# Weight units in the order gate, up, projection with one scaling pass each, and the low half of h on VectorE

### Which function is being tuned?

```python
x = x + 0.5 * ffn(layernorm(x), w_gate_up, w_proj)
x = x + attention(layernorm(x), ...)          # 32 query heads, 8 key heads, rotary
x = x + 0.5 * ffn(layernorm(x), w_gate_up, w_proj)

def ffn(x, w_gate_up, w_proj):                # D = 512, hidden 2048
    gate, up = split(x @ ternary_quant(w_gate_up).T)
    h = silu(gate) * up
    return rms_norm(h) @ ternary_quant(w_proj).T

def ternary_quant(w):                         # groups of 64, bf16
    scale = clip(mean(abs(w_g)), 1e-8)
    return clip(round(w_g / scale), -1, 1) * scale
```

### What was edited?

Units are now laid out as gate, up, projection of one chunk, and a projection unit holds that chunk's 128 hidden rows for all 512 outputs. So one factor scales the whole unit, in one pass. GpSimd takes the last two steps of two units in place of four. The low part of h moves from GpSimd to VectorE in both layers. The host lays the weights out to match.

```diff
-NU = 2 * HC + DC * DC
+NU = 3 * HC
-BLOCK = DC
-BLOCK_UNITS = 3 * BLOCK
-POOL_UNITS = 4
+POOL_UNITS = 2
 def gate_up_unit(c, n):
-    return c // BLOCK * BLOCK_UNITS + 2 * (c % BLOCK) + n
-def project_units(c):
-    first = c // BLOCK * BLOCK_UNITS + 2 * BLOCK
-    return slice(first, first + DC)
+    return SLOTS_PER_CHUNK * c + n
+def project_unit(c):
+    return SLOTS_PER_CHUNK * c + 2
...
+            def hidden_low(t, c):
+                r = 2 * c + t
+                dve.wait_ge(hhis, r + 1)
+                nc.vector.tensor_tensor(h_lo[t][:, place(t, c), :], h[:, r % HB, :], h_hi[t][:, place(t, c), :],
+                                        ALU.subtract).then_inc(hlos, 1)
...
-                for i in range(BLOCK):
-                    c = u // BLOCK_UNITS * BLOCK + i
-                    part = slice(i * P, (i + 1) * P)
-                    dve.wait_ge(hidden_range.sizing, c * hidden_range.STEPS + 5)
-                    last = nc.vector.scalar_tensor_tensor(out=wt[:, u, i, :], in0=kept[:, u % 2, part],
-                                                          scalar=hidden_range.inverse[:, c:c + 1],
-                                                          in1=sgn[:, u % SIGNS, part], op0=ALU.mult, op1=ALU.mult)
-                last.then_inc(wts, 1)
+                c = u // SLOTS_PER_CHUNK
+                dve.wait_ge(hidden_range.sizing, c * hidden_range.STEPS + 5)
+                nc.vector.scalar_tensor_tensor(out=wt[:, u].rearrange("p c n -> p (c n)"), in0=kept[:, u % 2, :],
+                                               scalar=hidden_range.inverse[:, c:c + 1], in1=sgn[:, u % SIGNS, :],
+                                               op0=ALU.mult, op1=ALU.mult).then_inc(wts, 1)
...
                 hidden(0, c)
+                if c > 0:
+                    hidden_low(1, c - 1)
                 slot(first + 1)
                 slot(first + 2)
+                hidden_low(0, c)
                 hidden(1, c)
...
+            hidden_low(1, HC - 1)
...
+            pool.wait_ge(veps, 1)
+            inverse_root(rstd[:, 0, :], var_eps[:, 0, :], rstds)
             for u in range(POOL_UNITS):
-                if u < NTILE:
-                    pool.wait_ge(veps, u + 1)
-                    inverse_root(rstd[:, u, :], var_eps[:, u, :], rstds)
...
+            pool.wait_ge(veps, 2)
+            inverse_root(rstd[:, 1, :], var_eps[:, 1, :], rstds)
             for c in range(HC):
                 for t in range(NTILE):
                     r = 2 * c + t
-                    pool.wait_ge(hhis, r + 1)
-                    nc.gpsimd.tensor_tensor(h_lo[t][:, place(t, c), :], h[:, r % HB, :], h_hi[t][:, place(t, c), :],
-                                            ALU.subtract).then_inc(hlos, 1)
...
-                                            wt[:, project_units(c), c % BLOCK, :],
+                                            wt[:, project_unit(c)].rearrange("p c n -> p (c n)"),
...
-                    pe.wait_ge(wts, project_units(c).stop)
+                    pe.wait_ge(wts, project_unit(c) + 1)
...
                                                in1=gate[:, c % 2, :], op0=ALU.mult, op1=ALU.mult).then_inc(hs, 1)
+                dve.wait_ge(hhis, c + 1)
+                nc.vector.tensor_tensor(h_lo[:, c % HR, :], h[:, c % HB, :], h_hi[:, c % HR, :],
+                                        ALU.subtract).then_inc(hlos, 1)
```

More of the change, by code:

```diff
@@ L436, in gate_up_unit @@
 def gate_up_unit(c, n):
-    return c // BLOCK * BLOCK_UNITS + 2 * (c % BLOCK) + n
-def project_units(c):
-    first = c // BLOCK * BLOCK_UNITS + 2 * BLOCK
-    return slice(first, first + DC)
+    return SLOTS_PER_CHUNK * c + n
+def project_unit(c):
+    return SLOTS_PER_CHUNK * c + 2
 FACTOR_AFTER = {gate_up_unit(c, 1): c for c in range(HC)}
 def is_project(u):
-    return u % BLOCK_UNITS >= 2 * BLOCK
+    return u % SLOTS_PER_CHUNK == 2
 def first_layer(nc, units, squares, square, neg_half, wt, rows, xn, src, ones, ident, hidden_range, balance, load_weights,
@@ L1137, in inverse_root @@
                 nc.gpsimd.tensor_tensor(out, in_, neg_half[:, 0:SUB], ALU.pow).then_inc(done, 1)
[L1139 to L1144, removed]
+            for c in range(1, HC):
                 pool.wait_ge(sqs, c + 1)
@@ L1709 @@
     a = {name.replace("L0_", ""): np.asarray(value) for name, value in inputs.items()}
-    gate_up = a["ffn_w_gate_up"].reshape(2, HC, P, D).transpose(1, 0, 2, 3).reshape(2 * HC, P, D)
-    proj = a["ffn_w_proj"].reshape(DC, P, DC, D).transpose(2, 0, 1, 3).reshape(DC * DC, P, D)
-    gate_up, proj = gate_up.reshape(DC, 2 * BLOCK, P, D), proj.reshape(DC, DC, P, D)
-    units = np.concatenate([gate_up, proj], axis=1).reshape(NU, P, DC, P).transpose(0, 3, 2, 1).reshape(NU, P, D)
+    gate_up = a["ffn_w_gate_up"].reshape(2, HC, P, DC, P).transpose(1, 0, 4, 3, 2)
+    proj = a["ffn_w_proj"].reshape(DC, P, HC, P).transpose(2, 3, 0, 1)[:, None]
+    units = np.concatenate([gate_up, proj], axis=1).reshape(NU, P, D)
     shared = {
```

### What does the profiler show before the change?

One profiled execution on the slowest core, in us unless ns is written; L12 is line 12 of the kernel. 1 busy time (PEld: TensorE's weight loads), 2 busy tenths in 40 slices (PEclk: granted clock), 3 DMA queues, 4 the chain that ended last, 5 costly groups with the idle time before them and its releaser, 6 DMA issues. The chain is left out here.

```text
span 609.9 us, 8729 instructions; the slowest of 8 cores (597.1 to 609.9 us)
## 1 busy us (share of the span) xinstructions
PE 525.4 (86%) x3158; PEld 203.4 (33%) x3158; DVE 417.9 (69%) x686; ACT 326.5 (54%) x599; POOL 193.9 (32%) x173
## 2 busy tenths in 40 slices
PE   1478678788788899997898999999999995999997
PEld 0233233333333345555211222222222232444443
DVE  2999999999999947334259799999999008111112
ACT  4567675677577230112011699998988761333331
POOL 1446445546455442111332300010011003254443
PEclk9899999999999999999655699999999998899999
DMA  7412235123120010001921300000000000000001
GB/s 204 140 37 68 69 104 177 54 70 86 53 52 19 0 35 2 0 27 36 162 59 50 109 31 10 11 20 19 19 2 19 19 18 0 1 0 2 0 2 69
DMA packets 17899, 28.29 MB, mean 46 GB/s; under 512 B 2232, under 2 KB 6712, under 8 KB 17852
## 3 DMA queue, kind: packets, MB, share of 16 engines
q1 hardware_dynamic: 17856, 27.73, 16.6%
HBM read 22.15 MB, written 3.41 MB: 42 GB/s over the span
## 5 line engine op out<-in xcount | busy, mean ns | idle before, releaser
L1571 DVE TENSOR_REDUCE at_neg_max<-at_max_ps 128x1 f32<-128x1024 f32 x128 | 148.2, 1212 | 26.1 <-PE at_max_ps L1371 25.5
L1553 ACT ACTIVATE at_probs<-at_score_ps 128x512 f32<-128x512 f32 x256 | 138.9, 596 | 25.0 <-PE at_score_ps L1387 20.8
L1371 PE MATMUL at_max_ps<-scratch,at_q 48*128 48x512 f16 x256 | 89.2, 435 | 8.4 <-DVE at_neg_max L1571 6.0
L1387 PE MATMUL at_score_ps<-at_q,scratch 50*128 50x512 f16 x256 | 83.3, 397 | 1.2 <-DMA at_q<-at_max_parts 1.2
L1396 PE MATMUL at_out_ps<-at_probs,v 128*32 128x256 f32 x1024 | 82.1, 400 | 0.7 <-ACT at_probs L1553 0.4
L931 PE MATMUL f_up_ps<-late,wt 128*128 128x512 f16 x256 | 60.4, 379 | 13.6 <-DVE scratch L624 13.6
L931 PE MATMUL f_gate_ps<-late,wt 128*128 128x512 f16 x256 | 62.1, 386 | 6.1 <-DVE late L613 3.4
L1108 DVE SCALAR_TENSOR_TENSOR f_h<-f_up_ps,hr_factor,f_gate 128x512 f32<-128x512 f32 x16 | 12.0, 751 | 67.9 <-PE f_up_ps L1161 67.9
L865 POOL TENSOR_TENSOR f_h_lo<-scratch,f_h_hi 128x512 f16<-128x512 f32 x16 | 28.1, 1759 | 54.5 <-ACT f_h_hi L798 54.5
L875 POOL TENSOR_TENSOR scratch<-scratch 128x512 f32<-128x512 f32 x30 | 42.0, 1400 | 0.0
L905 PE MATMUL f_total_ps<-early,f_group 128*128 128x512 bf16 x48 | 19.3, 402 | 25.5 <-ACT early L775 20.4
(11 more groups left out here) (160 smaller groups left out, 872.1 us busy)
## 6 DMA issues: line engine op xcount, KB each, us to landing
early<-units SPq DMA_DIRECT2D x48, 256.0 KB, 2.7
rows<-x SPq DMA_DIRECT2D x2, 1024.0 KB, 11.1
w_qkv<-w_qkv_t SPq DMA_DIRECT2D x1, 1536.0 KB, 6.5
q_rows<-late SPq DMA_DIRECT2D x12, 128.0 KB
at_q<-q_rows SPq DMA_DIRECT2D x8, 192.0 KB, 3.4
scratch<-k_rows SPq DMA_DIRECT2D x2, 672.0 KB, 10.3
late<-w_o_t SPq DMA_DIRECT2D x1, 1024.0 KB, 6.7
late<-at_out SPq DMA_DIRECT2D x8, 128.0 KB, 2.7
```

The costliest lines, as they stand in the source:

```text
L1371: done = nc.tensor.matmul(max_ps[m % 2][:, half * QB:(half + 1) * QB], q[held, n, j // SLOTS, c * P:(c + 1) * P], k[held, n, half * QB:(ha ...
L1387: nc.tensor.matmul(score_bank((n, unit))[:], k[held, n, kc * P:(kc + 1) * P], q[held, n, j // SLOTS, :], start=True, stop=True, tile_posit ...
L1553: nc.scalar.activation(probs[:, kc % PBUF, ORDER[i], :], score_bank((n, unit))[:], ACT.Exp, scale=HD ** -0.5).then_inc(exps, 1)
L1571: nc.vector.tensor_reduce(neg_max[:, n % 2, column:column + 1], max_ps[m % 2][:], AX.X, ALU.max, negate=True).then_inc(maxed, 1)
```

### How fast was the old version?

| what | value |
|---|---|
| time, median of 3 | 609.65 us (609.38 to 612.21) |
| the profiled execution's own time | 611.75 us |
| its span, core 3 (slowest); the others | 609.9 us; 597.1 to 599.8 us |
| granted TensorE clock of core 3 | 0.944 |
| first layer, 130 to 160 us: TensorE, VectorE, ScalarE, GpSimd busy | 25.44, 28.61, 21.23, 16.17 of 30 us |
| second layer, 550 to 565 us: the same | 15.00, 2.25, 4.98, 6.71 of 15 us |
| GpSimd's sums of squares in the first layer, L875 | 30 passes, mean 1400 ns |
| VectorE's second comparison pass, L649 | 46 passes, mean 616 ns |
| VectorE's sign pass of gate and up units, L670 | 28 passes, mean 516 ns |

### What was predicted before the run?

The prediction took VectorE, busy 28.6 of 30 us, to bound the first feed-forward layer. Work +1.1 and contention -1.7 us a chunk gave about -10 us over 16, with -0.5 us in the second layer: 600.5 us, range 591 to 610.

### Faster or slower?

New time over old: 0.9712, so faster.

The changed kernel takes 593.43 us (median of 4 runs, 592.68 to 594.23), the kernel before 610.93 us beside it (609.38 to 612.32): a ratio of 0.9712, 95% interval 0.9669 to 0.9755, or 17.5 us less. Its profiled execution has a span of 592.1 us on core 5, the slowest, and 578.2 to 579.4 us on six others. (Medians here are over all runs; ratios use only the fast ones, in which neither group of four cores was held back.)

The account below looks back on a forecast made before the run.

Parts of the forecast that it names:

- The time of that layer is VectorE's: First feed-forward layer: VectorE is busy 28.6 of 30 us and TensorE 25.4, so VectorE sets the layer's time.
- The cap named in the prediction: First feed-forward layer: TensorE's own 25.4 of 30 us caps the gain at some 25 us.
- the 0.5 us that were forecast: Second layer: only the last low part, 1.16 us on GpSimd, lies on the end, so -0.5 us.
- A GpSimd pass stops VectorE, 0.87 us each: First layer: about 55 us of contention over 62 GpSimd passes; 32 leave, taking off 28 us, 1.7 us a chunk.
- Low passes on VectorE, 0.62 us each, 20 us: First layer: 32 f32 passes for the low part of h come to VectorE, adding 20 us.
- Four passes a chunk at 0.2 us become one at 0.6: First layer's scaling passes, counted without contention; with low parts and two units, work grows by 1.1 us a chunk.
- Its other price for the new pass: First layer: 16 scaling passes of 128x512 at 818 ns, 13.1 us in place of 38.0, so 24.9 us less.
- The new unit order costs little: First layer: each chunk's gate and up are still made before the hidden pass that they follow.
- The rival: Contention falls only 0.7 us a chunk, VectorE waits for ScalarE, low passes cost 20 us: 614 us; slower by over 0.5%: 0.09.
- -10 us for the two: First layer: work without contention +1.1 us and contention -1.7 us a chunk, together -0.6, about -10 us over 16.

### Why was the prediction right in direction and short in size?

The forecast was 600.5 us, 9 us less than before, in a range of 591 to 610; measured were 593.4 us, 17.5 us less, inside the range and about twice the likeliest gain.

**The main cause.** The larger part of the gain is the new unit order together with the one scaling pass. Put alone into the old kernel they brought the time from 611.4 to 598.1 us and attention began 13.0 us sooner, of 19.45 us with the whole change. VectorE's loop over the chunks became 13.4 us shorter (6.6 us of its own work, 4.9 us of waiting for ScalarE, 1.8 us of stalls); the low part alone made it 7.8 us shorter. The two overlap: together they gave 15.7 us, so that the second to come adds only 7.9 us (order and scaling) or 2.3 us (low part), each with the change of units on GpSimd. Order and scaling are the larger part either way.

The two halves of that part need each other. The order alone, with four narrow scaling passes, gave 2.0 us at the start of attention and no difference in the total that can be measured (611.0 us); the one wide pass in their place gave 11.0 us more. It saves 6.3 us of VectorE's own work and 5.4 us of stalls in the loop: in a chunk, a pair of GpSimd passes stopped the four narrow passes for 1.91 us together (3.04 us in place of 1.13) but one wide pass for 0.91 (1.65 in place of 0.74). The interval from a chunk's second hidden pass (the VectorE pass that makes h) to the next chunk's first fell by it from 5.30 to 4.05 us, where ScalarE's six passes set it; other intervals gave 5.7 us back. Beside the single GpSimd passes of the changed kernel the wide pass was worth less, 4.3 us of loop: four narrow passes in its place gave 598.1 us. A smaller part lies ahead of the loop: two units on GpSimd in place of four, with the second reciprocal root made after them, brought attention forward by 3.6 us in the old kernel.

**"The time of that layer is VectorE's": right for the kernel before, half right for the one after.** Every part that moved the start of attention did so by VectorE's work, stalls or idle time. But in the changed kernel half of the intervals between hidden passes stand at 4.05 us, which ScalarE's passes set: with 32 GpSimd passes added beside VectorE they stayed at 4.05 us. The cap named in the prediction was TensorE's, and this one was not seen. In the second layer the chain that ended last shows only the last low part shorter, 0.70 us on VectorE in place of 1.16 on GpSimd, the 0.5 us that were forecast.

**A GpSimd pass stops VectorE, 0.87 us each: right in kind, 5 us too much in the sum.** The prediction priced contention by the number of GpSimd passes and took 28 us off for the 32 that leave. Between before and after the stalls fell from 50.0 to 27.3 us, 22.7 us; 62 passes had cost 0.81 us each, the 30 left cost 0.91. Put back alone into the changed kernel, as passes into a spare buffer, the low passes returned 20 to 23 us of stalls, moved attention by 21 us, and the kernel took 611.75 us. By the Trainium skill, "SBUF — State Buffer", section "SBUF: two separate sides", a VectorE instruction with two SBUF inputs and a GpSimd instruction that reads SBUF share one port pair: the one that starts first has it for the whole instruction and blocks the other. The traces agree for most passes seen here: a two-input bf16 pass that takes 0.41 us took 1.37 and 1.49 beside GpSimd's, and the hidden pass, whose other tensor input is in PSUM, kept 743 ns over 32 passes. One row goes beyond it: in the old kernel with only the low part moved, a GpSimd pass that began behind one VectorE pass did not get through when that pass ended but lasted 4.39 us, beside eight of them.

**Low passes on VectorE, 0.62 us each, 20 us: right.** Moved alone, in the old kernel (604.4 us), they added 18.8 us of work, and in the changed kernel they ran at 680 ns a pass with starts 0.60 us apart.

**"Four passes a chunk at 0.2 us become one at 0.6": this step failed.** It let the scaling save 0.2 us a chunk, 3 us in all. The narrow passes step at 0.27 us, the price that the same prediction used where it counted the contention, so the work alone was 0.4 us a chunk, 6.4 us. Its other price for the new pass, 818 ns like that of the difference pass, was off too: the 16 passes took 1581 ns each, as nearly all met a GpSimd pass. More, the count of GpSimd passes does not say what they cost; what they meet does. The row of the narrow passes had 38.0 us for 64 where 16 groups of 1.13 us make 18, and this excess of 20 us, the largest of any line, was spread evenly over GpSimd's passes and kept for the 30 that stay. Four narrow passes in a row are open to both passes of a pair, a wide one to one; beside a single GpSimd pass both lost the same 1.01 us.

**Two terms were put at nothing, and they make the shortfall.** Before, VectorE waited 7.4 us for ScalarE's gate: on core 0 four spells of 1.32 us, one in every four chunks, and 2.13 us ahead of the last hidden pass; the row was there to be read. With the new order each of these intervals holds a projection unit, whose work and stall fill the wait, and 2.2 us are left. And GpSimd's passes for units 1 to 3, ahead of the loop, had stopped VectorE there too, the second normalisation for one from 1.9 to 4.4 us; with GpSimd's part ahead of the loop as in the change and all else as before, attention came forward by 3.6 us. These two terms, 5.2 us of idle time and 3.8 us ahead of the loop, make about the 8.5 us by which the forecast fell short.

**"The new unit order costs little": right.** It gained 2.0 us.

**The rival** (614 us: the sum passes that are left stop VectorE for 1.2 us each or more, it waits for the high part too, and the low passes are paid in full) had one of its conditions met: the low passes cost 18.8 us. But a sum pass cost 0.91 us, the stalls fell by 1.4 us a chunk and not by 0.7, and VectorE hardly waited for the high part: its low passes have 0.1 us of idle time before them, all 32 together.

The sum on core 0: work +12.3 (low part +18.8, scaling -6.4), stalls -22.7, idle -5.2, together -15.7 in the loop (with rounding); before the loop -3.8. The prediction had work +18 and stalls -28: each is some 5 us too large and they cancel, so that its -10 us for the two came out by luck (measured -10.4). Attention moved by 19.45 us in the median of the cores. The slowest cores of the two profiled executions differ by 17.2 us there (296.1 and 278.9 us) and by 17.8 us at the end.

What stays open: how long the loop would be without the sum passes on GpSimd. The intervals that ScalarE holds at 4.05 us should not gain from it; the others still carry some of the 27.3 us. Nor was it tried to change the order of ScalarE's passes. All intervals and starts of attention come from one profiled execution of each kernel, not all on the same chip; between the cores of one execution the loop differs by at most 1.5 us.

### What carries over to other kernels?

Where two engines stop each other for whole instructions, price a stall by what the instruction meets: beside a pair of passes of the other engine a run of short passes was stopped twice and one wide pass once, and beside a single pass both were stopped once. So joining the pieces was worth 11.3 us of loop beside pairs, more than the 6.3 us of their own time, and 4.3 us beside single passes, less than it. What one part of a change is worth depends on which parts are already in.

Before summing an engine's savings over a loop, split the loop at its synchronising pass and ask of each interval who ends it. Here half of the intervals sit on ScalarE's 4.05 us, so stalls put there are free until VectorE's time passes that mark (with four narrow scaling passes it did, at 4.39 us). Moving the low part was worth 7.8 us of loop in the old kernel, and 2.3 us (with the two units) once order and scaling had been changed.

### What did the runs show of the hardware?

The contention goes both ways. In the old kernel with only the low part moved, a GpSimd sum pass, 1.26 us on average in the second layer, lasts 4.39 us in the first, while eight two-input passes of VectorE run back to back beside it at their own speed (core 0, the last of them, the hidden pass and the pass behind it shown):

```profile
145.97 4.39 POOL L882 TENSOR_TENSOR scratch<-scratch 128x512 f32<-128x512 f32 x1 [2.88 <-ACT scratch L812]
```

```profile
148.56 0.68 DVE L630 TENSOR_TENSOR scratch<-scratch 128x512 f16<-128x512 f32 x1
149.16 0.74 DVE L624 SCALAR_TENSOR_TENSOR scratch<-f_up_ps,hr_factor,scratch 128x512 f32<-128x512 f32 x1
149.82 1.10 DVE L646 SCALAR_TENSOR_TENSOR early<-early 128x512 bf16<-128x512 bf16 x1
```

The GpSimd pass ends at 150.36, 1.12 us after the eighth, and only the next weight pass is held up, by 0.43 us. So in some rows VectorE waits and in others GpSimd does, even for several passes; what decides it was not looked into. GpSimd was off the path, so its wait cost nothing.

A VectorE pass with one SBUF tensor input and f32 output was stretched too: four normalising passes took 4.42 us together beside GpSimd and 1.91 us alone. The exposure is not only that of two-input passes. The section of the Trainium skill named above, in "SBUF — State Buffer", lists VectorE's 2-port performance modes as the other kind that takes the shared pair; no row here says in which mode this pass ran.

Joining four passes of 128x128 into one of 128x512 saved 0.40 us with nothing beside them: from start to start a narrow pass takes 0.27 us and the wide one 0.67, so the full width in four pieces costs 1.6 times the one.
